# Expert stage of a decoder layer: another order of turning, splitting and copying around the gate, up and down products

## What was changed

TensorE turns the rows of the next visit between gate and up and no longer after up. ScalarE and VectorE split a visit's down weights first in the step, ahead of its activations; they take the turned rows ahead of the next gate weights. ScalarE copies the results of a visit one step later, early in the step. A short visit's activations are turned into the second bank of the down products and not into the second bank of the turned rows; so turning them waits for the copy of the results that stood there (`down_read`), and turning rows no longer waits for the split of activations (`act_split`).

```diff
         def turned(first, to, rows_of):
-            return flip_bank[1][0:rows_of, first * P:to * P].rearrange("p (i n) -> p i n", n=P)
+            return down_bank[1][0:rows_of, first * P:to * P].rearrange("p (i n) -> p i n", n=P)
...
                 if not isinstance(n, int) or n > R0:
                     pe.wait_ge(hT_ready, n - R0)
-
-                if not isinstance(n, int) or n > 1:
-                    pe.wait_ge(act_split, n - 1)
                 if this == SINGLE:
...
                 pe.wait_ge(act_ready, n + 1)
+                pe.wait_ge(down_read, n)
                 for it, k in inner_tiles(SINGLE):
-                    last = nc.tensor.transpose(flip_bank[1][0:k, it * P:(it + 1) * P],
+                    last = nc.tensor.transpose(down_bank[1][0:k, it * P:(it + 1) * P],
                                                flat(act_full)[:, it * P:it * P + k], ident[:, :])
...
                 widen(n, this, g_w, g_ready, gate_bank, silu_ready, gate_done)
                 if before == SINGLE:
                     turn_act(n - 1, trio(at, -1))
+                if after in ROUTES:
+                    flip(n + 1, after)
                 widen(n, this, u_w, u_ready, up_bank, act_ready, up_done)
                 if counting:
                     count_tokens()
-                if after in ROUTES:
-                    flip(n + 1, after)
                 if before is not None:
                     narrow(n - 1, before)
...
             def step(n, at, phases, own):
                 before2, before, this, after = phases
+                if fresh(before2, before):
+                    weights_high(n - 1, before, d_loaded, d_raw, d_w, down_done, d_hi)
+                if before == SINGLE:
+                    results(n - 2, before2)
                 if before is not None:
                     act_high(n - 1, before, trio(at, -1))
-                if fresh(before2, before):
-                    weights_high(n - 1, before, d_loaded, d_raw, d_w, down_done, d_hi)
+                if before2 in ROUTES and before != SINGLE:
+                    results(n - 2, before2)
                 silus(n, this)
-                if fresh(this, after):
-                    weights_high(n + 1, after, g_loaded, g_raw, g_w, gate_done, g_hi)
                 if after in ROUTES:
                     hT_high(n + 1, after)
                 if fresh(this, after):
+                    weights_high(n + 1, after, g_loaded, g_raw, g_w, gate_done, g_hi)
                     weights_high(n + 1, after, u_loaded, u_raw, u_w, up_done, u_hi)
-                if before in ROUTES:
-                    results(n - 1, before)
...
             def step(n, at, phases, own):
                 before2, before, this, after = phases
+                if fresh(before2, before):
+                    weights_low(n - 1, before, d_raw, d_w, d_hi, d_ready)
                 if before is not None:
                     act_low(n - 1, before)
-                if fresh(before2, before):
-                    weights_low(n - 1, before, d_raw, d_w, d_hi, d_ready)
+                if after in ROUTES:
+                    hT_low(n + 1, after)
                 if fresh(this, after):
                     weights_low(n + 1, after, g_raw, g_w, g_hi, g_ready)
                 if own == RANK_STEP:
                     read_counts()
                 products(n, this)
-                if after in ROUTES:
-                    hT_low(n + 1, after)
                 if fresh(this, after):
```

## What the kernel has to compute

```python
def _L0_ffn_ref(hidden_states, router_w, w_gate, w_up, w_down, sh_gate, sh_up, sh_down, sh_gate_w):
    B, S, H = (2, 512, 512)
    E, K = (16, 4)
    I_MOE, I_SH = (352, 1408)
    h = hidden_states.reshape(-1, orig[-1])
    logits = h @ router_w.T
    probs = jax.nn.softmax(logits.astype(jnp.float32), axis=-1)
    top_vals, top_idx = jax.lax.top_k(probs, K)
    ...
    g = jnp.einsum('nh,ehi->eni', h, w_gate)
    u = jnp.einsum('nh,ehi->eni', h, w_up)
    y = jnp.einsum('eni,eih->enh', jax.nn.silu(g) * u, w_down)
    routed = jnp.einsum('enh,ne->nh', y, comb)
    shared = jax.nn.silu(h @ sh_gate) * (h @ sh_up) @ sh_down
    sg = jax.nn.sigmoid(h @ sh_gate_w)
    return (routed + sg * shared).reshape(orig)
```

## Where the time went without the edit

| what | value |
|---|---|
| time, median of 3 | 2385.96 us (2383.04 to 2389.13) |
| profiled execution: its own time, its span | 2378.63 us, 2376.8 us |
| granted TensorE clock, mean | 0.979 |
| PE (TensorE matmul) busy | 2201.7 us, 93% |
| DVE (VectorE) busy | 1395.4 us, 59% |
| ACT (ScalarE) busy | 988.1 us, 42% |
| POOL (GpSimd) busy | 461.4 us, 19% |
| DMA | 342.60 MB, 144 GB/s over the span |

### One profiled run, no edit

One profiled execution on the slowest core, in us unless ns is written; L12 is line 12 of the kernel. 1 busy time (PEld: TensorE's weight loads), 2 busy tenths in 40 slices (PEclk: granted clock), 3 DMA queues, 4 the chain that ended last, 5 costly groups with the idle time before them and its releaser, 6 DMA issues. The chain is left out here.

```text
span 2376.8 us, 38809 instructions
## 1 busy us (share of the span) xinstructions
PE 2201.7 (93%) x13202; PEld 1924.6 (81%) x13202; DVE 1395.4 (59%) x2486; ACT 988.1 (42%) x2062; POOL 461.4 (19%) x447
## 2 busy tenths in 40 slices
PE   3899999999999999997887979999999999999998
PEld 2788888887888888886666769999888888888987
DVE  5555565556655665554776736326666666665555
ACT  2444444444444544443442221215565565565111
POOL 1222222222222222222004302710000000000343
PEclk9999999999999999998798989999999999999999
DMA  7311232212322211000114443836777777777566
GB/s 279 128 54 53 71 125 89 71 50 92 106 71 71 73 51 36 35 35 15 33 64 125 133 162 121 313 137 227 263 258 262 262 256 256 260 257 253 184 214 225
DMA packets 152867, 342.60 MB, mean 144 GB/s; under 512 B 9456, under 2 KB 94064, under 8 KB 140144
## 3 DMA queue, kind: packets, MB, share of 16 engines
q1 hardware_dynamic: 142576, 308.38, 38.8%
q0 software_dynamic: 10240, 33.56, 4.0%
HBM read 248.58 MB, written 83.89 MB: 140 GB/s over the span
## 5 line engine op out<-in xcount | busy, mean ns | idle before, releaser
L77 PE MATMUL attn_bank<-weights_w,weights_xt 128*128 128x512 f32 x768 | 309.2, 403 | 13.4 <-PEq L58 7.4
L79 PE MATMUL attn_bank<-weights_w,weights_xt 128*128 128x512 f32 x768 | 302.7, 394 | 0.0
L78 PE MATMUL attn_bank<-weights_w,weights_xt 128*128 128x512 f32 x768 | 302.2, 393 | 0.0
L775 POOL TENSOR_TENSOR attn_rms<-attn_sums,all_neg_half 128x4 f32<-128x4 f32 x128 | 132.5, 1036 | 763.0 <-DVE attn_sums L641 763.0
L559 ACT ACTIVATE attn_probs<-attn_bank,attn_neg_max 128x256 f32<-128x256 f32 x256 | 119.2, 471 | 292.7 <-DVE attn_neg_max L664 292.7
L77 PE MATMUL moe_gate<-moe_hT,moe_g_w 128*128 (+1 forms) x736 | 209.5, 285 | 27.8 <-DVE moe_hT L2117 17.4
L1922 POOL DMA_INDIRECT moe_got<-slot_out,moe_slot x64 | 68.7, 1073 | 734.0 <-DMA slot_out<-moe_y 646.5
L77 PE MATMUL moe_up<-moe_hT,moe_u_w 128*128 (+1 forms) x736 | 208.7, 284 | 0.0
L79 PE MATMUL moe_gate<-moe_hT,moe_g_w 128*128 (+1 forms) x736 | 208.2, 283 | 0.0
L78 PE MATMUL moe_gate<-moe_hT,moe_g_w 128*128 (+1 forms) x736 | 208.2, 283 | 0.0
L79 PE MATMUL moe_up<-moe_hT,moe_u_w 128*128 (+1 forms) x736 | 207.9, 282 | 0.0
(11 more groups left out here) (318 smaller groups left out, 5708.3 us busy)
## 6 DMA issues: line engine op xcount, KB each, us to landing
moe_d_raw<-in_w_down SPq DMA_DIRECT2D x48, 768.0 KB, 5.3
moe_g_raw<-in_w_gate SPq DMA_DIRECT2D x48, 704.0 KB, 6.6
moe_u_raw<-in_w_up SPq DMA_DIRECT2D x48, 704.0 KB, 5.9
moe_hT<-xt_scratch SPq DMA_DIRECT2D x32, 1024.0 KB, 6.5
weights_xt<-xt_scratch SPq DMA_DIRECT2D x31, 1024.0 KB, 6.5
slot_rows<-attn_zeros SPq DMA_DIRECT2D x24, 1024.0 KB, 8.6
moe_x_rows<-slot_rows SPq DMA_DIRECT2D x32, 512.0 KB, 4.5
slot_out<-moe_y SPq DMA_DIRECT2D x32, 512.0 KB, 6.2
```

The costliest lines, as they stand in the source:

```text
L77: nc.tensor.matmul(out, a_hi, b_lo, start=start, stop=False)
L78: nc.tensor.matmul(out, a_lo, b_hi, start=False, stop=False)
L79: return nc.tensor.matmul(out, a_hi, b_hi, start=False, stop=stop)
L775: nc.gpsimd.tensor_tensor(rms[:, n, :], sums[:, n, :], neg_half[:, 0:HG], ALU.pow).then_inc(rms_ready, 1)
```

## A guess before measuring

TensorE was taken to bound the routed stage, busy 95.97 of 100 us. From 2386 us, minus 26.6 us for two waits, plus 4 us for stalls, came about 2363 us, range 2350 to 2380.

## On the chip

The edit saved 1.4% of the run time.

The changed kernel takes 2354.06 us, the median of 4 runs (2349.32 to 2357.63). The kernel before, timed beside it, takes 2384.5 us (2383.0 to 2389.13). The ratio is 0.9864, with a 95% interval from 0.9844 to 0.9884: faster by 30 us, or 1.4%.

What follows compares the result with a forecast made beforehand.

Steps and rivals of the forecast that it cites:

- the gate wait: Gate of the second long visit waiting for the turned rows' low halves; turning after gate should remove it, 18.6 us over 16 groups.
- the second wait: Down product waiting for its split weights; splitting down weights ahead of the activations should remove it, 8.0 us over 16 groups.
- the two terms: Routed stage, 16 groups: 18.6 us for gate's wait plus 8.0 us for the down product's wait, 26.6 us won.
- the prediction's bound: Routed stage: no more can be won than TensorE's idle time, about 4 us in 100, some 25 us over 620 us.
- the new wait for the copy: Short visit's activations, turned only after the second long visit's results leave the bank: thin margin, 4 us allowed for stalls.
- the about 2 us that the prediction counted on: Store of results: should start about 2 us earlier, as the weights ahead of it in the queue come free earlier.
- the prediction's way to a slower kernel: Store no earlier: TensorE stands about 2 us per group, plus 1 us wait, 48 against 26.6, 2407 us; slower: chance 0.05.

## Afterwards

### Why the prediction was right, and where it was not

**The main cause of the outcome.** The kernel became 30 us faster (2384.5 to 2354.06 us) because TensorE, which bounds the routed part, lost two waits in each of 16 groups of visits: the gate of the second long visit waited for its turned rows, and the down product of the short visit for its split weights. With the rows of the next visit turned after the up product again, the gate wait came back, and the kernel took 2371.97 us; with the results copied at the end of the step again, the down product waited again, and it took 2366.53 us. In each of these two the other wait stayed away. In the length of a group (two long visits and a short one) the first is worth 1.55 us and the second 0.97 us beside the changed order of splits. The kernel before takes 2.24 us longer for a group than the changed one (36.01 against 33.77); with 1.55 us for the gate wait, that leaves, by difference, 0.69 us for the wait of the down product under the old order of splits.

**That the gate wait would go** by turning the rows behind the gate was right. Before, only the short visit's down product lay between turning and use. Now the up product lies there too, 4.3 us in a long visit. No row of the gate waiting for the turned rows is left in the routed stage, and putting the turning back brings 17.5 us in 15 waits. In that run ScalarE and VectorE stood idle for the turned rows (2.73 and 1.21 us), so the order in which they take them is not what the gate waits for.

**That splitting the down weights first would remove the second wait** was the step that failed. The wait went, but not by that. With the activations split first again and everything else as changed, the kernel took 2354.82 us, and the wait did not return. What removed it is the later copy of the results, to which the prediction gave no gain; that the forecast of this wait came true all the same is luck. Before, ScalarE copied two banks at the head of the short visit (about 1 us) ahead of both splits, and that visit is so short that its down product follows 4.7 us after its gate where nothing holds it up (1807.74 after 1803.01 in the changed kernel). The kernel before shows the copy, the splits and the product in its timeline:

```profile
1813.61 0.60 ACT L2073 ACTIVATE moe_y<-moe_down 128x512 f32<-128x512 f32 x1 [2.28 <-PE moe_down L79]
...
1815.41 1.48 ACT L2028 ACTIVATE moe_d_w<-moe_d_raw 128x1536 fp32r<-128x1536 f32 x1
...
1816.93 1.76 DVE L2105 TENSOR_TENSOR moe_d_w<-moe_d_raw,moe_d_w 128x1536 fp32r<-128x1536 f32 x1 [0.36 <-ACT moe_d_w L2028]
...
1818.82 0.49 PE L77 MATMUL moe_down<-moe_d_w,moe_act_w 128*128 128x512 f32 x1 [0.50 <-DVE moe_d_w L2105]
```

In the changed kernel the copy stands behind the splits, and they have about 1 us more. With the copy at the head again and the down weights split first, the product waits 0.7 us for the activations in place of 0.5 us for the weights: the order of the splits only chooses which comes last. The list of waits named the releaser rightly, VectorE's split of the down weights; what made it late stood in another engine's list, ScalarE's, ahead of both splits.

**The size of the two terms.** The prediction multiplied the waits of the matmul rows, 1.16 and 0.5 us, by 16 and got 26.6 us. The stage won 35.8 us, 2.24 us in a group. The kernel before shows the two matmuls ahead of the gate wait, and the one behind the gate's first:

```profile
1798.42 0.40 PE L78 MATMUL moe_down<-moe_d_w,moe_act_w 96*128 96x512 f32 x1
1798.65 0.40 PE L79 MATMUL moe_down<-moe_d_w,moe_act_w 96*128 96x512 f32 x1
...
1800.43 0.28 PE L78 MATMUL moe_gate<-moe_hT,moe_g_w 128*128 x1
```

Between the last matmul before the wait (1798.65) and the gate's first (1800.21) lay 1.56 us from start to start where neighbours lie 0.23 us apart, and the start after that was late by another 0.1: about 1.43 us lost, for a row that says 1.16. Put back, the wait cost 1.55 us. The last matmul's row of 0.40 us is longer than the 0.23 us between starts, so part of the gap is counted as busy. For the same reason the prediction's bound "not more than TensorE's idle time, 25 us in 620" did not hold.

The Trainium skill, on the page "Perfetto Trace Analysis", section "Tensor Engine Instruction (MATMUL, LD_WEIGHTS)", says that the end of a TensorE row is estimated and not observed. Rows of 0.40 us that start 0.23 us apart fit that. The Trainium skill also says on that page, in "Identifying the Most-Contended Engine", that matmul busy share is a poor measure of the room left and the share of weight loading a better one. This case agrees: in 100 us matmul busy rose from 95.97 to 100 us (4%) and weight loading from 89.20 to 94.40 us (5.8%), and the groups came 6.6% faster (33.77 us each in place of 36.01).

**That the new wait for the copy would leave about 4 us of stalls** was too careful. The store of the first long visit's results was issued 6.0 us after the short visit's gate before (1819.45 after 1813.42) and 4.2 us after it now (1807.24 after 1803.01), so it starts 1.8 us earlier, about the 2 us that the prediction counted on. ScalarE also asks for the buffer later, 10.5 us after that gate in place of 7.4, and its copy is done 1.5 us before TensorE turns the activations into the bank. ScalarE's waits for the store went from 113.5 us in 29 waits (71.4 and 42.1) to none, and TensorE never stands for that copy in the routed stage. So the prediction's way to a slower kernel, a store that comes no earlier, did not happen. But these 113.5 us were not the gain: with the activations split first, ScalarE waits 61.3 us for the store and the kernel is as fast.

**The total** came out at 2354 us where 2363 was forecast, inside the range of 2350 to 2380, partly because errors offset each other: 35.8 us won in the routed stage in place of 26.6, no stalls in place of 4 us, and about 5 us given back, which no term stood for. In the profiled executions the gathers of the routed results at the end took 161.6 us in place of 155.2. The experiments do not tie that to the change. The same stretch took 153.7 us with the activations split first, where the results are copied late as in the changed kernel, and 162.1 us with the copy at the end of the step, where they are copied early, so the later copy is not what lengthens it. In the traces other things of that stretch change with its length: between the first and the last gather VectorE stands 16.7 us for gathered rows before and 23.7 us after, and TensorE's down products stand 1.9 us before and 9.5 us after for activations that VectorE splits in the same list; the granted clock there is 0.99 before and 0.97 after. Which of these comes first, and why, stays open.

### What to carry to other kernels

On a pipelined matrix engine, price a stall by the distance from start to start against its neighbours, or by the length of a repeated group, and not by the idle time that its row shows: here a row that says 1.16 us stood for 1.55 us of time. Where an operand comes late, look through the producer's list for what stands ahead of it and is not urgent (here a copy of results) before changing the order of what is urgent. And to move a step forward, ask who still reads its buffer: without the other bank the early turning lost 1.68 us in each group.

### What the runs showed of the hardware

The length of the gathers at the end of the program varied in the profiled executions of the six kernels, one of each, from 153.7 us (with the activations split first) to 169.8 us (with the rows turned after up), with no tie found to the part that was changed. The time that TensorE's down products stand there for split activations goes with it: 2.0 us in the shortest, 14.9 us in the longest. The times of the kernel before ranged from 2376.25 to 2390.81 us in 14 runs, so a change of a few us is better seen in the length of a group in the trace; the 2.8 us over 15 groups of the run with the activations split first are such a one.
